# Bias rows of a GRU kernel: seeded by one matmul and spread by ScalarE, instead of broadcast loads and GpSimd sums

## The edit

- One array `bias` of eight rows is loaded by ScalarE's queue into rows 0 to 7 of a tile that GpSimd has zeroed. A 128x128 selector `own_rows`, with ones where row j or row 4 + j belongs to quarter j, multiplies it on TensorE in one K=128 matmul into the fourth `first_ps` bank. The result is the bias in the recurrence's layout; VectorE copies it to `bias_rec`. The fourth bank thus begins with its bias in place, and the other three get it by VectorE after the first weight chunk instead of the second.
- The four broadcast loads of `bias`, the broadcast loads of `b_in` and of `b_hh_rz`, and GpSimd's sums go. `b_in` is made by sixteen ScalarE copies from a quarter of `bias_rec` to each of the four quarters: eight of them ahead of the loop, four in each of steps 0 and 1.
- The products of `wq` with the rms weights move from GpSimd to VectorE, behind step 2. The warm-up has seven matmuls in place of eleven, and GpSimd's masks begin later.

```diff
@@ -100,10 +100,8 @@
         keys_wq, b_of_tok, att_early, last_part = b_in[:, 0:D], b_in[:, D:D + P], b_in[:, D + P:D + 2 * P], b_in[:, D + 2 * P:D + 3 * P]
         gmask = b_in[:, 2 * D:3 * D].rearrange("p (j u) -> p j u", j=NJ)
         w_stage = gcx[:, 0:12, :].rearrange("p q n -> p (q n)").rearrange("p (k n) -> p k n", k=NJ)
-        bias_in_rec = gcx[:, 12:14, :].rearrange("p q n -> p (q n)")[:, 0:6 * P]
-        bias_rec = bias_in_rec[:, 0:D]
-        zeros, rms_tok = gcx[:, 14, 0:P], gcx[:, 15, :]
-        b_hh_rz = gi[:, 0, 0:2 * D].rearrange("p (j n) -> p j n", j=NJ)
+        bias_rows, bias_rec = gcx[:, 12, :], gcx[:, 13, :]
+        zeros, own_rows, rms_tok = gcx[:, 14, 0:P], gcx[:, 14, P:2 * P], gcx[:, 15, :]
 
         gates_ps, keys_ps = pb("gates_ps"), pb("keys_ps")
         gi_ps = [pb("gi_ps0"), pb("gi_ps1")]
...
@@ -272,9 +271,6 @@
             sp.dma_start(x1t[:, 0], x_t_d[:, 0:NJ, :]).then_inc(x_first_in, 16)
             load_w_ih(0)
             load_w_ih(1)
-            for j in range(NJ):
-                sp.dma_start(bias_in_rec[j * B:(j + 1) * B, :], bias_d[j:j + 1, :].broadcast_to([B, 6 * P])
-                             ).then_inc(bias_in, 16)
             load_w_ih(2)
             load_x_t(1)
             load_w_ih(3)
...
@@ -289,10 +285,6 @@
             sp.wait_ge(w_ih_in[3], 16)
             load_w_hh(3)
             sp.wait_ge(w_hh_in[2], 16)
-            sp.dma_start(b_in[:], b_ih_d.rearrange("j n -> (j n)")[None, :].broadcast_to([P, 3 * D])
-                         ).then_inc(b_in_loaded, 16)
-            sp.dma_start(b_hh_rz.rearrange("p j n -> p (j n)"), b_hh_rz_d[None, :].broadcast_to([P, 2 * D])
-                         ).then_inc(b_in_loaded, 16)
             for j in range(NJ):
                 sp.dma_start(recs[j * B:(j + 1) * B].rearrange("p c u -> p (c u)"),
                              recs_d[j:j + 1, :].broadcast_to([B, 4 * P])).then_inc(consts_in, 16)
...
@@ -322,6 +314,15 @@
 
         @block.gpsimd
         def _(pool):
+            pool.memset(bias_rows, 0.0).then_inc(bias_cleared, 1)
+            pool.memset(own_rows, 0.0).then_inc(own_made, 1)
+            own = own_rows[0:2 * NJ, :].rearrange("p (j b) -> p j b", j=NJ)
+            for half_ in range(2):
+
+                pool.wait_ge(own_made, 1 + half_)
+                pool.affine_select(out=own, in_=own, compare_op=ALU.not_equal, fill=1.0, base=-NJ * half_,
+                                   pattern=[[-1, NJ], [0, B]], channel_multiplier=1).then_inc(own_made, 1)
+            pool.wait_ge(own_made, 3)
             pool.memset(ident[:], 0.0).then_inc(made, 1)
             pool.memset(same_b[:], 0.0).then_inc(made, 1)
             pool.memset(tok_of_b[:], 0.0).then_inc(made, 1)
...
@@ -355,15 +356,6 @@
                 pool.tensor_copy(br_t[:, :, bass.ds(nb * B, B)],
                                  br_turned[:].rearrange("p (k b) -> p k b", k=NJ)).then_inc(br_saved, 1)
 
-            pool.wait_ge(made, 9 + 3 * NJ)
-            pool.wait_ge(b_in_loaded, 32)
-            for j in range(NJ):
-                rz_cols = b_in[:, j * G3 + P:(j + 1) * G3]
-                pool.tensor_tensor(rz_cols, rz_cols, b_hh_rz[:, j, :], ALU.add).then_inc(b_in_ready, 1)
-            pool.wait_ge(b_in_ready, NJ)
-            pool.wait_ge(consts_in, 16 * (NJ + 2))
-            pool.tensor_tensor(wq, wq, rms_tok, ALU.mult).then_inc(wq_ready, 1)
-            pool.tensor_tensor(wq_rec, wq_rec, rms_rec, ALU.mult).then_inc(wq_ready, 1)
             with pool.Fori(1, NB) as i:
                 save_block(i - 1)
 
...
@@ -385,16 +377,26 @@
                 wait(act, gi_done, (quad - 1) * Q)
                 act.activation(xt_hi[:], x1t_of(quad), ACT.Copy).then_inc(x_hi_ready, 1)
 
+            def keep_b_in(j):
+
+                for g in range(NJ):
+                    ins = act.activation(b_in[g * B:(g + 1) * B, gi_cols(j)], bias_rec[j * B:(j + 1) * B, 0:G3], ACT.Copy)
+                ins.then_inc(b_in_ready, 1)
+
+            act.wait_ge(bias_cleared, 1)
+            act.dma_start(bias_rows[0:2 * NJ, :], bias_d).then_inc(bias_in, 16)
             act.wait_ge(zeros_made, 1)
             act.activation(scalar_warm[:], zeros[:, 0:1], ACT.Sigmoid).then_inc(warmed, 1)
             for k in range(NJ):
 
                 if k == NJ - 1:
-                    act.wait_ge(pe_warmed, Q + 1)
+                    act.wait_ge(pe_warmed, Q)
                     split_x(1)
                 act.wait_ge(w_ih_in[k], 16)
                 act.activation(w_ih_hi[:, k, :], w_stage[:, k, :], ACT.Copy).then_inc(w_hi_ready, 1)
-            act.wait_ge(first_seeded, Q)
+            act.wait_ge(bias_kept, 1)
+            for j in range(2):
+                keep_b_in(j)
             act.activation(bhh_n[:], bias_rec[:, 3 * P:], ACT.Copy)
 
             def seed_n():
...
@@ -487,6 +489,8 @@
                     act.activation(n[:, c], n[:, c], ACT.Tanh).then_inc(n_ready, 1)
                 if seeds:
                     seed_rz(i, s + 1, t + 1)
+                if peeled and s < 2:
+                    keep_b_in(s + 2)
                 if s % Q == 2 and not last:
                     split_x(i * 2 + s // Q + 2)
                 quad = i * 2 + s // Q - 1
...
@@ -645,7 +649,7 @@
                           ).then_inc(s2_laid, 1)
 
             pe.wait_ge(zeros_made, 2)
-            for t in (1, 3, 2, 0):
+            for t in (1, 2, 0):
                 pe.matmul(first_ps[t][:], xt_hi[:, 0, :], xt_hi[:], start=True, stop=True).then_inc(pe_warmed, 1)
 
             def keep_warm(times):
...
@@ -654,23 +658,29 @@
                     mm = pe.matmul(gates_ps[:], xt_hi[:, 0, :], xt_hi[:], start=True, stop=True)
                 return mm
 
-            keep_warm(7).then_inc(pe_warmed, 1)
+            keep_warm(3)
+            pe.wait_ge(own_made, 3)
+            pe.wait_ge(bias_in, 16)
+            pe.matmul(first_ps[Q - 1][:], own_rows, bias_rows, start=True, stop=True).then_inc(bias_laid, 1)
+            keep_warm(1).then_inc(pe_warmed, 1)
 
             pe.wait_ge(x_first_in, 16)
             for k in range(NJ):
                 pe.wait_ge(w_ih_in[k], 16)
                 for t in range(Q):
-                    if k == 2:
+                    if k == 0 and t == Q - 1:
+                        pe.wait_ge(bias_kept, 1)
+                    if k == 1 and t < Q - 1:
                         pe.wait_ge(first_seeded, t + 1)
                     for j in range(NJ):
                         mm = pe.matmul(first_ps[t][j * B:(j + 1) * B, 0:G3], x1t[:, 0, k, t::Q],
                                        w_stage[:, k, gi_cols(j)], start=False, stop=False, skip_group_check=True)
-                    if k == 1:
+                    if k == 0 and t < Q - 1:
                         mm.then_inc(first_laid, 1)
 
-            pe.wait_ge(made, 9 + 3 * NJ)
             pe.wait_ge(w_hi_ready, NJ)
             gi_chunk(Q, Q, 1, lo_last=True)
+            pe.wait_ge(made, 9 + 3 * NJ)
             for s in range(S):
                 step(0, s, first=True)
             with pe.Fori(1, NB - 1) as i:
...
@@ -932,6 +942,10 @@
                     split_x(quad + 2)
                 if tt == Q - 1:
                     add_turned(quad, slot)
+                if peeled and s == 2:
+                    dve.wait_ge(consts_in, 16 * (NJ + 2))
+                    dve.tensor_tensor(wq, wq, rms_tok, ALU.mult).then_inc(wq_ready, 1)
+                    dve.tensor_tensor(wq_rec, wq_rec, rms_rec, ALU.mult).then_inc(wq_ready, 1)
                 if peeled and s == 3:
                     dve.wait_ge(consts_in, 16 * (NJ + 2))
                     dve.transpose(beta_t[:], beta_rec).then_inc(beta_turned, 1)
...
@@ -1049,15 +1063,14 @@
             dve.memset(zeros, 0.0).then_inc(zeros_made, 1)
             dve.wait_ge(zeros_made, 1)
             dve.tensor_copy(xt_hi[:], zeros[:, None, :].broadcast_to([P, NJ, P])).then_inc(zeros_made, 1)
-            split_w(0)
-            dve.wait_ge(bias_in, 16 * NJ)
-            dve.tensor_tensor(bias_rec[:, P:3 * P], bias_rec[:, P:3 * P], bias_in_rec[:, D:], ALU.add
-                              ).then_inc(bias_summed, 1)
-            dve.wait_ge(bias_summed, 1)
-            for t in range(Q):
+            dve.wait_ge(bias_laid, 1)
+            dve.tensor_copy(bias_rec, first_ps[Q - 1][:]).then_inc(bias_kept, 1)
+            dve.wait_ge(bias_kept, 1)
+            for t in range(Q - 1):
 
                 dve.wait_ge(first_laid, t + 1)
                 dve.tensor_tensor(first_ps[t][:], first_ps[t][:], bias_rec, ALU.add).then_inc(first_seeded, 1)
+            split_w(0)
             split_w(1)
             split_x(1)
             split_w(2)
...
@@ -1237,9 +1250,9 @@
         "x_t": x.reshape(B, NQ, Q, NJ, NJ, B).transpose(3, 5, 1, 4, 0, 2).reshape(P, NQ * NJ, P),
         "cond": cond.reshape(B, NJ, P).transpose(1, 0, 2).reshape(P, P),
         "w_ih": by_chunk(inputs["L0_cond_W_ih"], (2, 0, 1)).reshape(D, 3 * D), "w_hh": inputs["L0_cond_W_hh"],
-        "b_ih": b_ih,
```

(18 more changed lines are left out.)

## The program it belongs to

```python
gi = x @ W_ih + b_ih
gh = h @ W_hh + b_hh
i_r, i_z, i_n = split(gi, 3); h_r, h_z, h_n = split(gh, 3)
r = sigmoid(i_r + h_r); z = sigmoid(i_z + h_z)
n = tanh(i_n + r * h_n)
h = (1 - z) * n + z * h          # then x + h, attention over 8 blocks of 128 rows, layer norm
```

## Where the time went without the edit

| what | value |
|---|---|
| time, median of 3 runs | 374.22 us (373.96 to 374.42) |
| profiled execution, its own time | 373.8 us |
| span of the profiled execution | 371.8 us |
| TensorE (PE) busy | 361.5 us, 97% |
| VectorE (DVE) busy | 266.2 us, 72% |
| ScalarE (ACT) busy | 157.6 us, 42% |
| GpSimd (POOL) busy | 16.6 us, 4% |
| chain that ended last | PE 86%, DMA 5%, DVE 3%, issue 2%, SPq 1%, ACT 1% |
| DVE product zh (line 904, 128x96), mean of 63 | 266 ns |
| idle of DVE before the sigmoid's result at step 3 | 1.75 us |
| idle of ACT before its first sigmoid of a step | 7.66 us |
| load of the first state (64 KB), issue to landing | 8.3 us |

### Its profile

How to read it: one execution, slowest core, us unless ns; L and a number is a source line. 1 busy time by engine, 2 the same in 40 slices (tenths; PEclk the granted TensorE clock), 3 DMA queues, 4 the chain that set the end, 5 groups by cost and what they waited for, 6 DMA issues and landing times.

```text
span 371.8 us, 9814 instructions
## 1 busy us (share of the span) xinstructions
PE 361.5 (97%) x3272; PEld 212.2 (57%) x3272; DVE 266.2 (72%) x1142; ACT 157.6 (42%) x505; POOL 16.6 (4%) x49
## 2 busy tenths in 40 slices
PE   8998999999999999999999999999999999999895
PEld 5545655566665556665556666555666655444572
DVE  2937667677676778676768767676867676888787
ACT  4402325262534344352526263434445255865510
POOL 5013000000000000000000000000000000100100
PEclk9999999999999999999999999999999999999999
DMA  8995544424232322324142323232232412111138
GB/s 285 409 329 138 175 103 147 109 60 101 72 99 71 90 66 62 99 56 113 38 104 48 99 71 99 71 97 71 51 98 60 109 43 71 51 30 33 28 136 317
DMA packets 28101, 40.06 MB, mean 108 GB/s; under 512 B 3121, under 2 KB 19121, under 8 KB 28081
## 3 DMA queue, kind: packets, MB, share of 16 engines
q1 hardware_dynamic: 28080, 39.79, 36.7%
HBM read 19.60 MB, written 4.19 MB: 64 GB/s over the span
## 4 chain that ended last, share of the span: by engine, by line
PE 86%; DMA 5%; DVE 3%; issue 2%; SPq 1%; ACT 1%; POOLq 0%; DVEq 0%; POOL 0%
PE gates_ps L622 42%; PE gi_ps L591 36%; DMA gcx<-in_w_ih_dram 2%; DMA w_hh<-in_w_hh_dram 2%; PE gi_ps L604 1%; PE third_ps L622 1%; PE keys_ps L622 1%; PE fourth_ps L622 1%; SPq L276 1%; PE first_ps L761 1%; PE keys_ps L742 1%; DMA h_tok<-hist 1%; PE gi_ps L695 0%; PE small_ps L761 0%; POOLq L29 0%
## 5 line engine op out<-in xcount | busy, mean ns | idle before, releaser
L622 PE MATMUL gates_ps<-w_hh,turned 128*32 128x384 f32 x1920 | 167.2, 489 | 0.4 <-DVE turned L836 0.3
L622 PEld LDWEIGHTS gates_ps<-w_hh,turned 128*32 128x32 f32 x1920 | 56.4, 109 | 84.7 <-issue 56.0
L591 PE MATMUL gi_ps<-w_ih_hi,xt_hi 128*128 128x384 f32 x240 | 86.8, 363 | 0.0
L591 PE MATMUL gi_ps<-w_ih_hi,xt_lo 128*128 128x384 f32 x240 | 80.7, 338 | 0.0
L591 PE MATMUL gi_ps<-w_ih_lo,xt_hi 128*128 128x384 f32 x240 | 79.7, 334 | 0.0
L478 ACT ACTIVATE rz<-gates_ps 128x256 f32<-128x256 f32 x59 | 22.7, 385 | 128.7 <-PE gates_ps L622 128.7
L898 DVE TENSOR_TENSOR rz<-gates_ps,rz 128x128 f32<-128x128 f32 x59 | 17.2, 292 | 75.7 <-ACT rz L478 75.6
L591 PEld LDWEIGHTS gi_ps<-w_ih_hi,xt_hi 128*128 128x128 f32 x240 | 44.9, 187 | 37.5 <-issue 36.9
L591 PEld LDWEIGHTS gi_ps<-w_ih_lo,xt_hi 128*128 128x128 f32 x240 | 45.1, 188 | 0.0
L591 PEld LDWEIGHTS gi_ps<-w_ih_hi,xt_lo 128*128 128x128 f32 x240 | 44.9, 187 | 0.0
L836 DVE STREAM_TRANSPOSE turned<-hist 128x32 f32<-128x32 f32 x189 | 36.1, 216 | 2.1
(11 more groups left out here) (230 smaller groups left out, 298.1 us busy)
## 6 DMA issues: line engine op xcount, KB each, us to landing
gi<-gi_tok SPq DMA_DIRECT2D x60, 192.0 KB, 3.4
x1t<-in_x_t_dram SPq DMA_DIRECT2D x16, 256.0 KB, 3.3
gcx<-in_x_tok_dram SPq DMA_DIRECT2D x16, 256.0 KB, 3.2
h_tok<-hist SPq DMA_DIRECT2D x64, 64.0 KB, 2.2
out_dram<-gcx SPq DMA_DIRECT2D x16, 256.0 KB, 2.1
gcx<-in_w_ih_dram SPq DMA_DIRECT2D x4, 768.0 KB, 6.6
w_hh<-in_w_hh_dram SPq DMA_DIRECT2D x4, 768.0 KB, 9.4
wo_t<-in_wo_t_dram SPq DMA_DIRECT2D x1, 1024.0 KB, 5.4
```

The costliest lines, as they stand in the source:

```text
L591: mm = pe.matmul(gi_ps[tok][:, 0:G3], a[:, k, :], w[:, k, gi_cols(j)], start=(m == 0), stop=(m == 3 * NJ - 1))
L622: mm = pe.matmul(gates_bank(t)[j * B:(j + 1) * B, P:], before[:, k * B:(k + 1) * B], chunk(w_hh, k, j), start=False, stop=(k == NJ - 1), s ...
```

## Timing with the edit

The edit saved 0.61% of the run time.

| | before | after |
|---|---|---|
| time, median of 5 runs | 374.42 us (373.96 to 374.76) | 372.26 us (371.71 to 372.42) |
| ratio after to before, 95% interval | | 0.9939 (0.9925 to 0.9952), so 1.8 to 2.8 us faster |
| span of the profiled execution | 371.8 us | 370.3 us |

The forecast was 372.1 us, with a range of 371.2 to 373.1 us.

A forecast was written before the change was run, and what follows sets the result against it. TensorE is busy nearly without a gap from 32 us on, so the change can only shift that stretch's start; load phase 1.1 us plus step 1 1.0 us gives 2.1 us, so 372.1 us, range 371.2 to 373.1.

The forecast's parts named there:

- first term: Load phase, ahead of step 0: w_hh sooner and an earlier projection start, gain 0.8 to 1.5 us, likeliest 1.1.
- The weights come sooner: Load phase: without four broadcast bias loads w_hh lands about 1.5 us sooner, and TensorE's 0.80 us wait goes.
- The projection starts 0.4 us earlier: Warm-up: four matmuls of about 0.46 us go, one of 0.86 us comes; projection some 0.4 us earlier if biases land by 5 us.
- Step 1's state: Step 1's state update reached TensorE 0.99 us late, a VectorE product taking 1.25 us beside GpSimd's; moving GpSimd's work gains 1.0 us.
- The way to a slower time: Load phase: bias rows crawl behind weight traffic, projection starts near 11 us, 4.3 us late; about 376.4 us, chance 5%.

## Review

### Why the prediction was right in its sum and wrong in one of its steps

The main cause of the measured gain of 2.2 us is that two stalls of TensorE ahead of the loop went. From the start of step 0 to that of step 1 it took 6.02 us before and 5.02 us after; from step 1 to step 2, 6.08 us and 5.02 us. That is 1.00 + 1.06 = 2.06 us, next to 2.16 us between the medians. In the traces 0.45 us of it was given back: step 0 started at 19.97 us, 19.52 us before, so the third step started 1.61 us sooner and the span fell by 1.5 us. The traced execution of the kernel before was 0.6 us faster than its median; where the median one loses that, no trace shows.

That the sum of 2.1 us came out is in part luck. Its first term, 1.1 us, left 0.3 us for an earlier start of the projection beside the 0.80 us wait; the wait gave 0.2 us more and the start nothing.

- **The weights come sooner.** The prediction had the four broadcast bias loads hold up the weights behind them by about 1.5 us, which caused TensorE's 0.80 us wait for the last chunk of w_hh in step 0. Right in its mechanism: SyncE's wait for the third w_hh chunk ended at 20.58 us before and at 18.94 us after, 1.64 us sooner; with the loads alone left out of the old kernel the time fell by 1.0 to 1.8 us, and put back into the new one they gave 1.4 us back. In the old kernel SyncE also took 2.32 us to issue the four loads, so that it issued the third w_ih chunk only at 4.49 us; but the DMA engines had a busy share of 0.94 or more in each microsecond from 2 to 9 us, so they did not lack work. The step was undersized: the bytes alone are nearer 1.0 us than the 0.9 us reckoned (4 x 96 KB at 410 GB/s), and a wait that reads 0.80 us cost 1.00 us from step start to step start.
- **The projection starts 0.4 us earlier.** This step failed. The prediction had four warm-up matmuls go and one f32 matmul, which lays the biases, come. The start was 6.73 us against 6.72 us, and the first group of the projection then took 1.17 us where it had taken 0.70. The term at fault is the bias matmul: it was sized at 0.86 us from matmuls of the projection, which ran at TensorE's higher rate, but it stands in the warm-up, where a 512-column matmul starts every 0.43 us (512 / 0.43 = 1.2 GHz) although the profile's granted clock reads 1.00 there. From its start to the projection's it took 2.41 us (4.32 to 6.73 us), where the prediction's terms, the bias matmul and one warm-up matmul behind it, give 0.86 + 0.46 = 1.32 us. With that warm-up matmul removed, 1.53 us passed (4.47 to 6.00 us). So four warm-ups of 0.43 us were traded for 1.5 to 2.0 us, close to nothing.
- **The start is not the same in every trace.** With the same warm-up the projection started at 6.73 us in the change, at 6.47 us with the products back on GpSimd and at 5.99 us with the old bias loads back; in the old form at 6.72 us twice with its bias loads and at 6.14 and 6.29 us without them. This spread, 0.6 to 0.7 us, is larger than the term. The weights did not hold these starts, since the first w_ih chunk was in by 5.8 us in every trace; in the old form the seven warm-up matmuls themselves took 3.19 us in one trace and 2.53 us in another. Whether the edits move this or it differs from execution to execution is not shown, since each kernel has one trace. The Trainium skill, in "TensorE: Matmul & The Clock Gate", section "What's actually happening", says that the number of matmuls at the lower level varies from run to run of one kernel. No run here shows that for one kernel; the starts just named fit it.
- **Step 1's state.** The prediction had one VectorE product on two SBUF tiles (zh) stretched from 0.27 to 1.25 us by a GpSimd product, and a gain of 1.0 us. Right: zh took 0.25 us afterwards and the step lost 1.06 us. With the products alone moved to VectorE in the old kernel, zh and the step fell just so, while b_in, the input bias that VectorE also waited for, came as late as ever; with the products back on GpSimd in the new kernel nothing was lost, since there the long one ended 1.7 us ahead of zh. This is shown by the traces; the times alone show it weakly. Moving the products alone gave 0.4 us (0.0 to 0.8); with the bias loads already left out, moving them as well gave 0.13 us more (372.68 against 372.81 us), which lies within the noise.
- **Everything behind the second step.** Nothing was forecast there, and in the full change nothing showed: from the third step's start to the end it took 340.2 us before (371.8 - 31.62) and 340.3 us after. It isn't so of each part alone. With only the products moved, the time fell by 0.4 us instead of 1.0: 0.30 us went into another meeting of a GpSimd product with zh near the end, where zh took 0.67 us and TensorE waited 0.24 us, 0.24 us into a later and longer step 0, and 0.07 us into a step in the middle.
- **The way to a slower time,** as the prediction had it, was that the 16 KB of bias rows crawl behind the weights on their own queue. That did not come: TensorE entered the bias matmul at 4.32 us with no wait, so they had landed within 3.0 us of their issue at 1.29 us.

The Trainium skill, in "SBUF — State Buffer", section "SBUF: two separate sides", says that VectorE and GpSimd share one pair of SBUF ports as a lock: a VectorE instruction with two SBUF inputs and a GpSimd instruction that reads SBUF exclude each other, and the later one stands still to the other's end. The traces agree. Before, GpSimd's product ran from 29.33 to 30.62 us and zh, which reads two SBUF tiles, ended at 30.74 us (29.49 + 1.25); two VectorE additions with one operand in PSUM, beside GpSimd's sums, kept their length (0.56 us each, as in the median of all 60).

Two things stay open. Why the transfers run at 246 to 281 GB/s from 7 to 9 us in the three traces with the bias loads, and at 384 to 400 in the five without, was not tried: each load repeats one row, and each writes 32 partitions only. And with the loads back in the new kernel the last w_hh chunk came 0.9 us later than in the old kernel with the same loads.

### What to carry to other kernels

Broadcast loads of small constants in the middle of a weight stream can cost more than their bytes (here 1.64 us for 384 KB); load the few rows once and spread them on an engine that idles. A GpSimd product is harmless or costs up to its whole length by where it meets a VectorE instruction with two SBUF inputs on the critical path, so look at each meeting in the timeline, not at GpSimd's busy share of 4%. Measure a stall from the start of one step to the next, and size matmuls inside a warm-up by their neighbours there.

### What the runs showed of the hardware that was not expected

- The first projection starts at different times in traces of kernels with the same warm-up (5.99 to 6.73 us), and in the traces this passes on to the end: with the products back on GpSimd, step 0 started 0.71 us earlier than in the change, ahead of anything edited, and the span was 0.7 us shorter (369.6 and 370.3 us).
- A 512-column warm-up matmul starts every 0.43 us (512 / 0.43 = 1.2 GHz, the lower of TensorE's two levels) while the profile's granted clock reads 1.00. The last ones of the same warm-up, in the old kernel without the bias loads, start 0.23 us apart.
- Four loads of 96 KB, about 1.0 us of bytes at 410 GB/s, put the third w_ih chunk from 9.3 to 9.5 us (five traces without them) to 11.5 to 11.6 us (three with them), some 2 us later, in the old kernel and in the new.
